# Attention A: the causal mask by Pool instead of TensorE, and the adapter projection by 16 products a group

**Profiler page.** One profiled execution on the slowest core, in us unless ns is written; L12 is line 12 of the kernel. 1 busy time (PEld: TensorE's weight loads), 2 busy tenths in 40 slices (PEclk: granted clock), 3 DMA queues, 4 the chain that ended last, 5 costly groups with the idle time before them and its releaser, 6 DMA issues.

```text
span 1116.8 us, 15634 instructions; the slowest of 8 cores (1108.3 to 1116.8 us)
## 1 busy us (share of the span) xinstructions
PE 1031.0 (92%) x5304; PEld 783.6 (70%) x5304; DVE 762.5 (68%) x1826; ACT 569.4 (51%) x1175; POOL 312.3 (28%) x213
## 2 busy tenths in 40 slices
PE   2988999999999999999999967989989999999858
PEld 2766777777777777777777644668876888876647
DVE  7766877877878778777778779743673326727752
ACT  3515676767677677776767755831112010217610
POOL 2113432624425235335324015410131000014310
PEclk9989999999999999999999977889897999997969
DMA  7032143333243442432432443254202012126001
GB/s 246 16 88 74 34 116 87 87 97 83 77 116 82 95 110 70 114 74 73 116 87 61 109 132 113 90 173 140 76 1 76 1 38 109 61 57 138 29 1 38
DMA packets 39356, 94.46 MB, mean 85 GB/s; under 512 B 13390, under 2 KB 14446, under 8 KB 39278
## 3 DMA queue, kind: packets, MB, share of 16 engines
q1 hardware_dynamic: 38222, 92.35, 30.3%
q0 software_dynamic: 1056, 1.13, 0.4%
HBM read 47.09 MB, written 10.44 MB: 52 GB/s over the span
## 4 chain that ended last, share of the span: by engine, by line
PE 76%; DVE 11%; issue 3%; ACT 3%; DMA 2%; SPq 2%; POOL 2%; ACTq 0%; DVEq 0%; POOLq 0%
PE banks L817 19%; PE banks L1848 14%; PE banks L702 10%; PE banks L587 6%; PE banks L653 5%; PE banks L455 2%; PE banks L844 2%; PE banks L2082 2%; PE banks L2187 2%; PE banks L1838 2%; PE banks L2156 1%; PE banks L1786 1%; PE banks L656 1%; PE banks L2120 1%; DVE prob_lo L681 1%
## 5 line engine op out<-in xcount | busy, mean ns | idle before, releaser
L665 ACT ACTIVATE banks<-banks 128x512 f32<-128x512 f32 (+3 forms) x384 | 184.0, 479 | 130.9 <-PE banks L656 85.0
L681 DVE TENSOR_TENSOR prob_lo<-banks,prob_hi 128x512 fp32r<-128x512 f32 (+3 forms) x384 | 210.8, 549 | 8.9 <-ACT prob_hi L674 8.5
L674 ACT CAST prob_hi<-banks 128x512 fp32r<-128x512 f32 (+3 forms) x384 | 185.0, 482 | 8.3
L614 DVE CUSTOM_DVE_ANT_0 banks<-banks,mask_max 128x128 f32<-128x128 f32 (+3 forms) x256 | 126.2, 494 | 69.3 <-PE banks L587 68.8
L587 PE MATMUL banks<-kst,qst 96*128 96x512 f32 (+3 forms) x384 | 155.4, 406 | 8.0 <-DMA kst<-srck_lo 2.8
L653 PE MATMUL banks<-qst,kst 98*128 98x512 f32 (+3 forms) x384 | 138.9, 362 | 8.4 <-DVE prob_lo L681 7.8
L702 PE MATMUL banks<-prob_hi,vst 128*66 128x512 f32 (+3 forms) x384 | 134.6, 351 | 3.4 <-ACT y_out L717 3.1
L817 PE MATMUL banks<-xt_hi,wq_hi 128*128 128x512 f32 x336 | 134.5, 400 | 2.0 <-DVE vst L924 1.9
L817 PE MATMUL banks<-xt_hi,wq_lo 128*128 128x512 f32 x336 | 133.9, 399 | 0.0
L817 PE MATMUL banks<-xt_lo,wq_hi 128*128 128x512 f32 x336 | 133.1, 396 | 0.0
L702 PE MATMUL banks<-prob_lo,vst 128*66 128x512 f32 (+3 forms) x384 | 131.8, 344 | 0.0
(11 more groups left out here) (280 smaller groups left out, 2020.1 us busy)
## 6 DMA issues: line engine op xcount, KB each, us to landing
wq_raw<-w_qkv_dram SPq DMA_DIRECT2D x24, 512.0 KB, 4.1
X<-x_in_dram SPq DMA_DIRECT2D x8, 1024.0 KB, 9.8
qst<-srcq_hi SPq DMA_DIRECT2D x64, 128.0 KB, 2.3
kst<-srck_hi SPq DMA_DIRECT2D x64, 128.0 KB, 2.4
w_raw<-w_base_dram SPq DMA_DIRECT2D x12, 512.0 KB, 5.7
qst<-srcq_lo SPq DMA_DIRECT2D x32, 128.0 KB, 2.4
kst<-srck_lo SPq DMA_DIRECT2D x32, 128.0 KB, 2.4
y<-y_out SPq DMA_DIRECT2D x64, 64.0 KB, 2.1
```

The costliest lines, as they stand in the source:

```text
L614: dve.tensor_tensor_reduce(out=scores, in0=scores, in1=mask_max[:, HALF - (k1 - k0):HALF], scale=1.0, scalar=LOWEST, op0=ALU.add, op1=ALU. ...
L665: act.activation(scores, scores, ACT.Exp, scale=SCALE_A).then_inc(SA.exp_done, 1)
L674: act.copy(phl[0][:, u % HA.ring, 0:q1 - q0], main_bank(u)[:, 0:q1 - q0]).then_inc(SA.hi_done, 1)
L681: dve.tensor_tensor(phl[1][:, u % HA.ring, 0:q1 - q0], main_bank(u)[:, 0:q1 - q0], raw(phl[0][:, u % HA.ring, 0:q1 - q0]), ALU.subtract).t ...
```

**Starting point.**

- time, median of 3 runs: 1118.01 us (1117.15 to 1118.39)
- time of the profiled execution: 1118.87 us
- its span, slowest core (core 2): 1116.8 us
- busy in the span: PE, VectorE, ScalarE, Pool: 92%, 68%, 51%, 28%
- line 656, mask products: x256, 235 ns mean busy
- line 844, adapter products: x384 (three groups of 128), 223 ns mean busy
- line 501, Pool affine_select of 128x128 f32: x1, 0.3 us busy

**Computes.**

```python
def attn_a(x, w_attn, w_proj, adapter_wte, gating):      # x (2, 1024, 1024), 32 heads of 32
    q, k, v = split(einsum('btc,oc->bto', x, w_attn))    # then per head; rope on q and k
    scores = einsum('bhqd,bhkd->bhqk', q, k) / sqrt(32)
    attn = softmax(where(causal, scores, -inf))
    y = einsum('bhqk,bhkd->bhqd', attn, v)
    _, ak, av = split(einsum('btc,oc->bto', adapter_wte[None], w_attn))   # 10 adapter rows
    a = gating[0] * softmax(einsum('bhqd,xhkd->bhqk', q, ak) / sqrt(1024))
    y = y + einsum('bhqk,xhkd->bhqd', a, av)
    return einsum('btc,oc->bto', y, w_proj)

x = x + attn_a(layernorm(x), ...)
x = x + ffn(layernorm(x), ...)      # base weights plus 8 low-rank experts
x = x + attn_b(layernorm(x), ...)
x = x + ffn(layernorm(x), ...)
```

**Modification.** The score tiles on the diagonal are no longer masked by a TensorE product. After the exponential and the split, Pool sets both parts of the 128x128 corner to zero with one affine_select, and the value products of these tiles wait for Pool (`masked`). The adapter rows lie side by side as one operand of 42 columns (high and low), and the weights of keys and values too, so that 16 products of 256 columns take the place of 48 of 128. ScalarE copies out the low rows, VectorE adds them. The gate is multiplied into the adapter's values, and in the last group the division of the adapter's probabilities moves from VectorE to Pool. The second maximum of a row starts from the first one, so one combining step per head goes. In the first group the adapter's products are placed between the first maxima, and the weights for group 1 are loaded ahead of the row of maxima. Pool's work is laid out by slot, with the weights' low parts in halves.

```diff
         self.main = [(t, max(t * P, h * HALF), (h + 1) * HALF) for t, h in order]
-        order = ((4, 1), (5, 1), (6, 0), (7, 0), (7, 1), (6, 1), (3, 0), (1, 0), (4, 0), (0, 0), (5, 0), (2, 0))
-        self.max = [(t, h * HALF, min((h + 1) * HALF, (t + 1) * P), t if h == 0 else 4 + t) for t, h in order]
+        self.diagonal = [q0 == t * P for t, q0, _ in self.main]
+        order = ((0, 0), (1, 0), (4, 0), (5, 0), (3, 0), (2, 0), (6, 0), (5, 1), (7, 0), (4, 1), (7, 1), (6, 1))
+        self.max = [(t, h * HALF, min((h + 1) * HALF, (t + 1) * P), 4 + t if h == 0 and t >= 4 else t) for t, h in order]
+        self.left_half = {i: order.index((t, 0)) for i, (t, h) in enumerate(order) if h}
         self.n = len(self.main)
...
             if k1 == (qt + 1) * P:
+                above = LOWEST
+                if i in HA.left_half:
+                    left = HA.left_half[i]
+                    dve.wait_ge(SA.max_used, HA.items * hb + max_index(j, left, first) + 1)
+                    above = m_part[:, j % 2, HA.max[left][3]:HA.max[left][3] + 1]
                 dve.tensor_tensor_reduce(out=scores, in0=scores, in1=mask_max[:, HALF - (k1 - k0):HALF], scale=1.0,
-                                         scalar=LOWEST, op0=ALU.add, op1=ALU.max, accum_out=to).then_inc(SA.max_used, 1)
+                                         scalar=above, op0=ALU.add, op1=ALU.max, accum_out=to).then_inc(SA.max_used, 1)
             else:
                 dve.tensor_reduce(to, scores, AX.X, ALU.max).then_inc(SA.max_used, 1)
-            if i == HA.n - 1:
-                lo, n2 = 4, 4
-                dve.wait_ge(SA.max_used, HA.items * hb + n + 1)
-                dve.tensor_tensor(m_part[:, j % 2, lo:lo + n2], m_part[:, j % 2, lo:lo + n2],
-                                  m_part[:, j % 2, 8:8 + n2], ALU.max).then_inc(SA.m_ready, 1)
 
...
 
+        def masked_by_pool(g, k):
+
+            return HA.diagonal[k % HA.n]
+
+        def masks(g, k):
+
+            return 4 * g * sum(HA.diagonal) + k // HA.n * sum(HA.diagonal) + sum(HA.diagonal[:k % HA.n + 1])
+
+        def pool_mask(pool, g, k):
+
+            if not masked_by_pool(g, k):
+                return
+            u = HA.slots * g + k
+            pool.wait_ge(SA.lo_done, u + 1)
+            corner = prob[:, :, u % HA.ring, 0:P]
+            pool.affine_select(out=corner, in_=corner, compare_op=ALU.is_ge, fill=0.0, base=0, pattern=[[0, 2], [1, P]],
+                               channel_multiplier=-1).then_inc(masked, 1)
+
         def pe_scores(pe, g, k, first=False):
 
+            g, k = g + k // HA.slots, k % HA.slots
             j, c = divmod(k, HA.n)
...
             kt, q0, q1 = HA.main[c]
-            diag = q0 == kt * P
             bank = main_bank(u)
             mm = pe.matmul(bank[:, 0:q1 - q0], kst[:, j % 4, kt * P:(kt + 1) * P], qst[:, j % 4, q0:q1],
                            start=True, stop=True)
-            if diag:
+            if HA.diagonal[c] and not masked_by_pool(g, k):
                 mm = pe.matmul(bank[:, 0:P], ident16[:], mask_main[:], start=False, stop=True, skip_group_check=True)
...
             u = HA.slots * g + k
-            pe.wait_ge(SA.lo_done, u + 1)
+            if masked_by_pool(g, k):
+                pe.wait_ge(masked, masks(g, k))
+            else:
+                pe.wait_ge(SA.lo_done, u + 1)
             if k == 0:
                 pe.wait_ge(SA.v_lo, 2 * g + 2)
             if kt == 0 and y_index(g, j, half):
                 pe.wait_ge(SA.y_in, y_index(g, j, half))
             for s in range(2):
                 mm = pe.matmul(y_bank_a[:, q0 - half * HALF:q1 - half * HALF], vst[:, kt, value_slot(g, j), :],
-                               phl[s][:, u % HA.ring, 0:q1 - q0], start=(kt == 0 and s == 0),
+                               prob[:, s, u % HA.ring, 0:q1 - q0], start=(kt == 0 and s == 0),
                                stop=True, skip_group_check=True)
...
 
-        PROJECT_AT = {Q0: range(41, 48), Q1: range(0, 7), K0: range(7, 14), K1: range(14, 21), V0: range(24, 31), V1: range(31, 38)}
-        KEYS_VALUES_AT, TURN_KEYS_AT = range(21, 24), 25
-        SCORES_AT, TURN_V_AT = (33, 39), (38, 41)
-        COPY_OUT_AT = {0: Q0, 7: Q1, 14: K0, 21: K1, 31: V0, 38: V1}
-        ADAPTER_EVICT, ADAPTER_OUT_AT = 24, (34, 40)
+        PROJECT_AT = {Q0: range(39, 48), Q1: range(0, 7), K0: range(7, 14), K1: range(14, 21), V0: range(22, 30), V1: range(30, 38)}
+        KEYS_VALUES_AT, TURN_KEYS_AT = range(21, 23), 26
+        SCORES_AT, TURN_V_AT = (33, 39), (37, 41)
+        COPY_OUT_AT = {0: Q0, 7: Q1, 14: K0, 21: K1, 30: V0, 38: V1}
+        ADAPTER_EVICT, ADAPTER_HI_AT, ADAPTER_OUT_AT = 23, 25, (34, 40)
+        ADAPTER_SUM_AT = 24
         ROPE_DVE_AT, ROPE_HI_AT = ((1, 3), (9, 11), (15, 16), (22, 23)), (7, 15, 19, 25)
-        ADAPTER_KEYS_DVE, VALUES_AT = 28, (39, 43)
+        ADAPTER_KEYS_DVE, VALUES_AT = 27, (38, 42)
         RECIPROCALS = 7
-        ADAPTER_EARLY = (37, 38)
-        WEIGHTS, STACKS = (22, 35, 38), (27, 33, 45, 3)
-        DENOMINATORS, STORE, ADAPTER_STORE = 8, 16, 41
+        ADAPTER_EARLY = (39, 40, 46)
+        ROPE_POOL_AT = ((2, 4, 8), (10, 12, 16), (15, 17, 20), (22, 24, 26))
+        RESULT_SUM_AT, RESULT_AT = (6, 7), (13, 14)
+        WEIGHTS_HI_AT, WEIGHTS_LO_AT = (27, 32, 43), ((28, 30), (33, 35), (44, 46))
+        WEIGHTS, STACKS = (22, 25, 38), (27, 33, 45, 3)
+        DENOMINATORS, STORE, ADAPTER_STORE = 8, 16, 42
         PROJECTION = 3 * CC
...
             if step == 0:
+                pe.wait_ge(SA.w_lo, 3 * g + 3)
                 if g:
                     pe.wait_ge(SA.raw_in, rope_count(g, 2))
                 else:
-                    pe.wait_ge(a_vt_in, 2)
-            n = 2 * CC
-            for part, c in [divmod(i, CC) for i in range(step * n // steps, (step + 1) * n // steps)]:
-                for m, (x, a) in enumerate(PRODUCTS):
-                    mm = pe.matmul(out[0:AK, part * P:(part + 1) * P], at[x][:, c, :], wq[1 + part][a][:, c, :],
-                                   start=c == 0 and m == 0, stop=c == CC - 1 and m == 2)
-                if c == CC - 1:
-                    mm.then_inc(akv_mm, 1)
-
-        def act_a_adapter_keys_values(act, g):
-
-            out = aux(g, KEYS_VALUES)
-            act.wait_ge(akv_mm, 2 * g + 2)
+                    pe.wait_ge(SA.raw_in, 1)
+            for c in range(step * CC // steps, (step + 1) * CC // steps):
+                for a in range(2):
+                    mm = pe.matmul(out[0:32 + AK, 0:2 * P], at[:, c, :], w_keys_values[:, :, a, c, :],
+                                   start=c == 0 and a == 0, stop=c == CC - 1 and a == 1)
+            if step == steps - 1:
+                mm.then_inc(akv_mm, 1)
+
+        def act_a_adapter_low(act, g):
+
+            act.wait_ge(akv_mm, g + 1)
             if g:
-                act.wait_ge(akv_tr, g)
+                act.wait_ge(akv_sum, g)
+            act.copy(kv_low[:].rearrange("k s c -> k (s c)"), aux(g, KEYS_VALUES)[32:32 + AK, 0:2 * P]).then_inc(akv_low, 1)
+
+        def dve_a_adapter_sum(dve, g):
+
+            dve.wait_ge(akv_low, g + 1)
+            if g:
+                dve.wait_ge(akv_tr, g)
+                dve.wait_ge(av_lo, g)
+            flat = [t[:].rearrange("k s c -> k (s c)") for t in (kv_cur, kv_low)]
+            dve.tensor_tensor(flat[0], aux(g, KEYS_VALUES)[0:AK, 0:2 * P], flat[1], ALU.add).then_inc(akv_sum, 1)
+
+        def act_a_adapter_hi(act, g):
+
+            act.wait_ge(akv_sum, g + 1)
+            if g:
                 act.wait_ge(av_out, 16 * g)
-            act.copy(k_cur[:], out[0:AK, 0:P])
-            act.copy(v_cur[:, 0, :], out[0:AK, P:2 * P]).then_inc(akv_out, 1)
+            act.activation(v_cur[:, 0, :], kv_cur[:, 1, :], ACT.Copy, scale=gate[0:AK, 0:1]).then_inc(av_hi, 1)
 
...
 
-        def pool_a_weights_lo(pool, g, p):
-
-            pool.wait_ge(SA.w_hi, 3 * g + p + 1)
-            pool.tensor_tensor(wq[p][1][:], wq_raw[p][:], raw(wq[p][0][:]), ALU.subtract).then_inc(SA.w_lo, 1)
-
-        def pool_a_weights(pool, g, p):
+        def pool_a_weights_hi(pool, g, p):
 
             pool.wait_ge(SA.w_in[p], 16 * g + 16)
             pool.tensor_copy(wq[p][0][:], wq_raw[p][:]).then_inc(SA.w_hi, 1)
-            pool_a_weights_lo(pool, g, p)
+
+        def pool_a_weights_lo(pool, g, p, halves=range(2)):
+
+            pool.wait_ge(SA.w_hi, 3 * g + p + 1)
+            for i in halves:
+                chunks = slice(i * CC // 2, (i + 1) * CC // 2)
+                last = pool.tensor_tensor(wq[p][1][:, chunks, :], wq_raw[p][:, chunks, :], raw(wq[p][0][:, chunks, :]), ALU.subtract)
+            if halves[-1] == 1:
+                last.then_inc(SA.w_lo, 1)
 
...
 
-            if not more:
-                a_result_add(pool, g - 1)
-                a_result(pool, g - 1)
-                pool_adapter_zero(pool)
-                for k in range(HA.slots):
+            for k in range(HA.slots):
+                pool_mask(pool, g, k)
```

(179 more changed lines are left out.)

49 lines of the change are left out of this document (25 added, 24 removed).

**Outcome.** New time over old: 0.9724, so faster.

The changed kernel takes 1085.61 us, median of 10 runs, against 1118.01 us. The ratio is 0.9724, 95% interval 0.9706 to 0.9743: 32 us faster. Executions in which cores of a die (cores 0 to 3, or 4 to 7) were slowed are left out of the ratios, and of the run with the mask put back the stages are read on die 0 alone.

What follows compares the result with a forecast made beforehand. TensorE was taken to set the pace in groups 0 to 6, VectorE in the last. The terms 27 + 7 + 3 + 2 = 39 us, some returning as waits for VectorE, gave a forecast of 1081 us, range 1073 to 1094 us.

Steps and rivals of the forecast that it cites:

- The masks: Groups 0 to 6 of attention A: TensorE sets the pace; 224 masks at 0.12 us each give 27 us.
- The adapter products: Groups 0 to 6: 16 products of 256 columns replace 48 taking 2.89 us, saving 1.0 us a group, 7 us.
- What was given back: Some of the 39 us sum should return as waits for VectorE, which rises towards 85% busy; no separate size.
- Pool's answer: Selects near 0.6 us fit; if late, value products wait 0.2 us for 256 tiles, 51 us: 1130 us; slower, chance 0.05.
- The last group: Last group of attention A: VectorE binds, 32 masks give nothing, divisions moved to Pool give about 2 us.
- Ahead of group 0, and in it: Ahead of group 0: adapter products (2.89 us) and group 1's weight load (5.76 us), placed earlier, give 3 us.

**Why the prediction was right, and which steps missed.**

The forecast was 1081 us, 37 us less than before; the kernel takes 1085.6 us, 32 us less, inside the range of 1073 to 1094 us that was given. The direction and the main cause held: the masks that left TensorE gave 18 us by the ratios and 21 us by the stages. Four terms of the sum were off: the masks, the gain ahead of group 0 and the time given back to the slow side, the last group to the fast side. That they largely cancelled is luck: had the last group given the 2 us of the forecast, the kernel would have taken 1095 us, just outside the range.

**The masks, the main cause: right in mechanism, sized too high.** The step was: in groups 0 to 6 TensorE sets the pace, a mask costs the distance between starts (0.12 us) and not its busy time (0.235 us), 224 masks are 27 us. With the mask alone put back on TensorE the kernel lost 18 us by the ratios, and 21 us by the stages (groups 1 to 5 go from 75.8 to 79.0 us). That is 21 / 224 = 0.09 us for a mask. The busy time would have said 53 us. Part of the missing 0.03 us shows in the distances of the two kernels (core 3 of both). In 23 of the 32 masked slots of a group, the distance from the score product to the start behind the maximum product grows by 0.12 to 0.13 us with the mask. In 8, where the score product has 128 columns, it grows by 0.07 to 0.08 us, because 0.05 to 0.08 us of extra distance are there without a mask too. In the one that is left, TensorE waits some 0.3 us for VectorE in the changed kernel, and not in the kernel with the masks on TensorE. So 32 masks are 3.6 us a group by their distances and 3.2 us by the stage, and that wait is most of the difference. Without the masks' gain groups 1 to 5 would take longer than before, 79.0 against 78.1 us.

**The adapter products: right by their starts.** The step was: 16 products of 256 columns take the place of 48 of 128 and save 1.0 us a group. The starts show 2.88 us become 1.88 us a group, 7 us over groups 0 to 6. No run put them back alone, so that these 7 us left the time is not shown.

**What was given back: missed.** The forecast let "some" of the sum return as waits for VectorE and named no place. The change also moved the first product of the next queries from slot 41 to slot 39 and the values' copies only from 39 to 38. That product needs the bank from which VectorE takes the values, so TensorE stops for 1.6 to 1.7 us in each of groups 0 to 5. With the queries' product put back to slot 41, the stop went and 5.3 us came back over six groups, 0.9 us in each; instead TensorE waits for ScalarE there, 0.6 us a group. Groups 1 to 5 were to gain 4.9 us each and gained 2.0 to 2.6 us: the masks' size is 0.6 us of the difference, this stop 0.9 us, and the other 1 us was not isolated.

**Pool's answer: right.** The step was: a select of two parts takes near 0.6 us, the 32 of a group fit beside Pool's other work, and only if Pool answered late could the change lose. A select takes 0.44 us. Over the whole kernel the value products waited 3.0 us for Pool (value products' idle time by releaser, us and times):

```profile
its engine sat idle before it (us, times) until:
  issue: 12.4, 37
  ACT y_out L743: 4.5, 7
  POOL prob L662: 3.0, 11
  DVE prob L704: 1.3, 1
```

**The last group: the step that failed.** The step was: the group is bound by VectorE, so its masks give nothing and the divisions that go to Pool give about 2 us. It gave 11.5 us (86.8 to 75.3 us). That its masks give nothing was right: put back, they cost 0.1 us there. But the divisions were priced without their rows. Put back alone they cost 4.1 us, since VectorE paces the group. A load of the adapter's scores that the change issues two slots ahead of the group, in place of its first slot, cost 1.9 to 2.6 us when put back alone. The rest, near 5 us, was not isolated. The trace before shows what in it is likely: two VectorE operations of the last group took over 2 us each, beside a long addition and a long product of Pool. VectorE's timeline there, then Pool's:

```profile
653.25 2.08 DVE L621 TENSOR_TENSOR m_part<-m_part 128x4 f32<-128x4 f32 x1
...
656.75 0.55 DVE L1456 SCALAR_TENSOR_TENSOR a_e<-a_e,gate,a_s 128x320 f32<-128x320 f32 x1
...
668.86 2.17 DVE L1456 SCALAR_TENSOR_TENSOR a_e<-a_e,gate,a_s 128x320 f32<-128x320 f32 x1
```

```profile
652.95 2.37 POOL L1082 TENSOR_TENSOR y<-y,y_low 128x1024 f32<-128x1024 f32 x1 [44.97 <-DMA d_col<-y_out]
668.33 2.35 POOL L1088 TENSOR_TENSOR vt<-y,vt 128x1024 f32<-128x1024 f32 x1 [13.01 <-DMA vt<-rd_dram]
```

The combination of maxima (line 621) started 0.3 us after Pool's 2.37 us addition and ended with it; the division at 668.86 started during Pool's next operation, ended 0.35 us after it and took 2.17 us, where the one at 656.75 took 0.55 us. The change takes both VectorE operations out of this group and cuts both Pool operations into halves; 2.08 - 0.16 + 2.17 - 0.55 = 3.5 us is what the two lost (0.16 us is the median of line 621). Over the eight cores such operations lost 1.8 to 3.5 us in this group, and the first of them is a piece of its own on this core's chain of work that ended last:

```profile
653.25 2.08 DVE m_part L621
```

The granted clock of TensorE (as a share of full speed) in the last group also rose, from 0.81 to 0.96 on the cores shown. TensorE's busy share doesn't tell why: it was 79% before (69.36 of 87.70 us) and 78% after (59.76 of 76.30 us). The cores of the changed kernel have 0.88 to 0.98 there and take 74.3 to 76.3 us; how much of the 11.5 us the clock carries stays open.

**Ahead of group 0, and in it: missed.** The step was: the adapter's products (2.89 us) and the load of group 1's weights (5.76 us) lie on the chain ahead of group 0, and to place them earlier gives 3 us there. Ahead of group 0 nothing changed (88.4 us in both). The load was misplaced: on the core that was read it starts at 93.41 us, behind the first exponential (88.82 us), and so inside group 0. And before the change the adapter's products ran during the transfer of the row of maxima, which the first score product needs. This is the load of the low part of that row before, issued as the 48 products begin on that core (84.02 us):

```profile
83.98 0.64 SPq L628 DMA_DIRECT2D qst<-m_row_lo  x1
```

After the change the products run earlier, and nothing covers the transfer of the row:

```profile
87.68 0.65 SPq L633 DMA_DIRECT2D qst<-m_row_lo  x1
...
89.52 0.50 PE L676 MATMUL banks<-qst,kst 98*128 98x512 f32 x1 [1.64 <-DMA qst<-m_row_lo]
```

On all eight cores TensorE waits 1.6 us for it there, and on none before. The gain came inside group 0, which lost 6.0 us, 3.6 more than the later groups. The early load of group 1's weights is worth 1.2 us of that by the run that put it back. The other 2.4 us were not tried; before the change TensorE stood for 1.85 us inside group 0, on every core, at the first of six products for the adapter's scores, which now run ahead of the first exponential without a wait:

```profile
90.78 0.43 PE L827 MATMUL banks<-srcq_hi,ak_cur 128*40 128x512 f32 x1 [1.85 <-DVE ak_cur L882]
```

**What to carry to other kernels.**

Price an instruction on a full engine by the distance between starts with and without it, also in the product behind it: here a mask of 0.235 us busy time was worth 0.09 us. When a schedule is packed tighter, check for each bank that changes hands that its last reader still ends ahead of the next writer; one bank taken over two slots earlier stopped TensorE for 1.7 us a group here, and 0.9 us of that came back when the product went back. And price the operations that leave a pacing engine from their own rows in that stage, even in a stage that looks like a side effect: the last group gave a third of this gain. Before a piece of the chain is moved earlier, look for what it was covering: here the adapter's products had covered the transfer of the row of maxima, and moving them gave nothing ahead of group 0.

**What the runs showed of the hardware that was not expected.**

A VectorE operation with both inputs in SBUF that started during a Pool operation that reads SBUF did not end before Pool's operation did. The addition of 128x4 elements on line 621 took 161 ns at least, 164 ns as the median and 2083 ns at most, beside Pool's 2.37 us addition. The view of this line in the kernel before, min/median/max in ns:

```profile
L621 DVE TENSOR_TENSOR m_part<-m_part x32: 161/164/2083, 82.0 to 703.7; 128x4 f32<-128x4 f32 x32
```

The median hides how common this is: 15 of these 32 additions took over 300 ns, and together they took 17.6 us, where 32 of 0.16 us would be 5.3 us. Of the 256 on all eight cores, 118 started while a Pool operation ran, and each of them ended 16 to 91 ns behind that operation's end; none of the other 138 took more than 168 ns. The change does away with all of them.

The Trainium skill, "SBUF — State Buffer", section "Who interferes with whom", says that a VectorE instruction with two SBUF inputs contends with a Pool instruction that reads SBUF, that the ports the two share are an exclusive lock, and that the order of issue decides who blocks. By that rule line 621 cannot end ahead of Pool's addition, and the trace agrees: 653.25 + 2.08 = 655.33 us against 652.95 + 2.37 = 655.32 us. VectorE's low-part subtraction, which reads one input from PSUM, is untouched: 0.55 us on average before and after, though Pool's busy time grew from 312 to 431 us.

With the divisions put back on VectorE, one division on each core started while Pool filled a tile with zeros, which reads nothing, and took 0.49 us like the others. On core 0, VectorE and then Pool:

```profile
637.63 0.49 DVE L1522 SCALAR_TENSOR_TENSOR a_e<-a_e,a_s 128x320 f32<-128x320 f32 x1
```

```profile
636.40 1.80 POOL L1582 MEMSET av<- 128x2048 f32 x1
```
